# Gate scores from raw rows, one-hot tiles on one engine, shares behind the first slot, gathers four ahead

**Profile.** One profiled execution on the slowest core, in us unless ns is written; L12 is line 12 of the kernel. 1 busy time (PEld: TensorE's weight loads), 2 busy tenths in 40 slices (PEclk: granted clock), 3 DMA queues, 4 the chain that ended last, 5 costly groups with the idle time before them and its releaser, 6 DMA issues. The chain is left out here.

```text
span 2105.3 us, 38588 instructions
## 1 busy us (share of the span) xinstructions
PE 1774.0 (84%) x12936; PEld 1662.2 (79%) x12936; DVE 1431.0 (68%) x2666; ACT 1082.7 (51%) x1814; POOL 624.5 (30%) x407
## 2 busy tenths in 40 slices
PE   6897796889894649799999976999996788379997
PEld 4796695888894545699999975999994578379997
DVE  4663764787686475899999974556654398646664
ACT  2333332677783314576776743666663243246764
POOL 0110211464451000233242202444440055124443
PEclk9999896899997779899999976999998899579998
DMA  1220224367622220100000041444212121424432
GB/s 53 83 69 26 75 69 151 113 202 224 185 39 49 88 90 7 48 29 28 15 27 14 15 153 38 145 145 126 45 25 51 46 70 41 150 66 107 138 79 52
DMA packets 54087, 167.16 MB, mean 79 GB/s; under 512 B 7122, under 2 KB 34130, under 8 KB 46386
## 3 DMA queue, kind: packets, MB, share of 16 engines
q1 hardware_dynamic: 29986, 134.93, 18.3%
q0 software_dynamic: 18240, 24.92, 6.9%
q10 hardware_dynamic: 5776, 6.24, 0.8%
HBM read 144.17 MB, written 23.28 MB: 80 GB/s over the span
## 5 line engine op out<-in xcount | busy, mean ns | idle before, releaser
L1608 PE MATMUL mix_pup<-mix_rows_t,mix_up 128*128 128x128 f32 x4432 | 518.7, 278 | 11.7 <-ACT mix_rows_t L1666 11.7
L1608 PEld LDWEIGHTS mix_pup<-mix_rows_t,mix_up 128*128 128x128 f32 x4432 | 511.2, 194 | 13.7 <-ACT mix_rows_t L1666 13.7
L1899 DVE TENSOR_TENSOR mix_down<-mix_w_down,mix_down 128x2048 fp32r<-128x2048 f32 (+1 forms) x95 | 206.2, 2170 | 172.0 <-ACT mix_down L1699 172.0
L1967 POOL DMA_INDIRECT slot_out<-mix_y,mix_ids x95 | 153.9, 1620 | 393.1 <-ACT mix_y L1673 264.0
L1958 POOL DMA_INDIRECT mix_rows<-slot_rows,mix_ids x95 | 205.2, 2160 | 88.8 <-PE mix_prow L1594 47.3
L57 PE MATMUL mix_pout<-mix_down,mix_h_t 128*128 128x256 f32 x702 | 207.9, 296 | 2.7 <-ACT mix_y L1673 1.5
L59 PE MATMUL mix_pout<-mix_down,mix_h_t 128*128 128x256 f32 x702 | 200.0, 285 | 0.0
L58 PE MATMUL mix_pout<-mix_down,mix_h_t 128*128 128x256 f32 x702 | 200.0, 285 | 0.0
L1524 ACT COPY mix_up<-mix_w_up 128x1800 f32 (+2 forms) x95 | 160.5, 1689 | 67.4 <-issue 66.5
L1034 ACT CAST heads_att_t<-heads_turned 128x512 fp32r<-128x512 f32 (+1 forms) x352 | 132.1, 462 | 108.3 <-PE heads_turned L982 108.3
L1699 ACT CAST mix_down<-mix_w_down 128x2048 fp32r (+1 forms) x95 | 167.5, 1763 | 22.4 <-PE mix_pout L59 20.5
(11 more groups left out here) (339 smaller groups left out, 3869.2 us busy)
## 6 DMA issues: line engine op xcount, KB each, us to landing
mix_w_down<-in_w_down SPq DMA_DIRECT2D x24, 1024.0 KB
mix_w_up<-in_w_up SPq DMA_DIRECT2D x16, 1028.0 KB, 5.3
mix_w_up<-in_w_up SPq DMA_DIRECT2D x8, 2048.0 KB, 7.8
att_adj<-in_adj_rows SPq DMA_DIRECT2D x22, 704.0 KB, 4.0
mix_w_up<-in_w_up SPq DMA_DIRECT2D x8, 1536.0 KB, 6.6
spread_adj<-in_adj_t SPq DMA_DIRECT2D x11, 704.0 KB, 4.1
heads_mask<-in_adj_rows SPq DMA_DIRECT2D x11, 704.0 KB, 4.0
gat_adj<-in_adj_t SPq DMA_DIRECT2D x11, 704.0 KB, 4.0
```

The costliest lines, as they stand in the source:

```text
L1608: ins = pe.matmul(pup[b][k][:, (m - m0) * P:(m - m0 + 1) * P], up[u][:, w:w + P], rows_t[u][:, c, :], start=(c == 0), stop=(c == DC - 1))
L1899: dve.tensor_tensor(low[:, :].unsqueeze(1), weights.down[:, bass.ds(own_side, 1), 0:KH * D], high[:, :].bitcast(F32).unsqueeze(1), ALU.sub ...
L1967: pool.indirect_dma_start(out=acc[:, :], out_offset=bass.IndirectOffsetOnAxis(ap=ids[:, j:j + 1], axis=0), in_=y[u][:, :], in_offset=None, ...
```

**Starting point.**

| | us |
|---|---|
| median of the timed runs | 2095.21 |
| profiled execution, its time / its span | 2107.74 / 2105.3 |
| PE, DVE, ACT, POOL busy in the span | 1774.0, 1431.0, 1082.7, 624.5 |
| mix0, in the span: stage begins, first up product | 326.45, 380.54 |
| mix1, in the span: `ids` written, first up product | 1279.79, 1293.51 |
| mix2, PE busy between 1900 and 2087 | 187.00 of 187.00 |
| mix1, PE busy between 1310 and 1560 | 250.00 of 250.00 |
| mix0, PE busy 400 to 500 / 500 to 600 | 92.95 / 88.81 of 100 |

**Task.**

```python
xn = layernorm(x)                       # no gain, no offset
logits = xn @ Wg (+ bg in mix0)         # 16, 8 and 8 experts
best two experts; shares = their softmax weights
y = sum(share_k * expert_k(xn))         # expert: 256 -> 1024, 1024, 768 -> 256
x = x + y                               # mix0: x + layernorm(xn + y) * gamma + beta
```

**Change tried.** Each gate matrix is centred once in the first stage (its column means subtracted), so that raw x times the centred gate, scaled by the row's inverse deviation, gives the scores. The normalised rows are now written by ScalarE after its copies for scoring. Scores stay in two PSUM tiles and are scaled on VectorE in two batches; the gate bias of mix0 is added there and not by a product. Both halves of the one-hot tile come from VectorE; the product for the row numbers starts with its first half. The shares are computed after VectorE's first weight copy, and their product follows the up products of slot 0. ScalarE waits for the shares at the first result instead of before the slots. Four buffers hold gathered rows, so the PE loop has four slots in its body. The addition of the offset to x in mix0 is one GpSimd operation ahead of the gathers, where 11 stood between them.

```diff
...
+        @block.tensor
+        def _(pe):
+            pe.wait_ge(made, 3)
+            pe.wait_ge(gates_in, 16 * len(EXPERTS))
+            for n, E in enumerate(EXPERTS):
+                for c in range(DC):
+                    ins = pe.matmul(sums[:, n * P:n * P + E], g.ones[:, :], raw[n][:, c, :], start=(c == 0), stop=(c == DC - 1))
+            ins.then_inc(summed, 1)
...
+            dve.wait_ge(summed, 1)
+            for n, E in enumerate(EXPERTS):
+                dve.scalar_tensor_tensor(g.gates[n][:, :, :], each(sums[:, n * P:n * P + E], DC), -1.0 / D,
+                                         raw[n][:, :, :], ALU.mult, ALU.add).then_inc(made, 1)
+            dve.wait_ge(made, 9)
...
         @block.tensor
         def _(pe):
-            pe.wait_ge(loaded, 16 * n_loads)
...
             def turn(a):
                 bank, i = turned[a % 3], ORDER[a]
-                pe.wait_ge(rows_ready, a + 1)
                 if a > 2:
                     pe.wait_ge(xt_ready, a - 2)
                 for c in range(DC):
-                    ins = pe.transpose(bank[:, c * P:(c + 1) * P], xn[:, i, c * P:(c + 1) * P], g.ident[:, :])
+                    ins = pe.transpose(bank[:, c * P:(c + 1) * P], g.x[:, i, c * P:(c + 1) * P], g.ident[:, :])
...
             def score(a):
+                part = int(a >= SCORES[1][0])
+                at_col = (a - SCORES[part][0]) * E
                 pe.wait_ge(xt_ready, a + 1)
-                if a > 1:
-                    pe.wait_ge(logits_ready, a - 1)
                 for c in range(DC):
-                    ins = pe.matmul(plog[a % 2][:, 0:E], xtb[a % 3][:, c, :], wg[:, c, :],
-                                    start=(c == 0), stop=(c == DC - 1 and bg is None))
-                if bg is not None:
-                    ins = pe.matmul(plog[a % 2][:, 0:E], g.ones[0:1, :], bg[:, :], start=False, stop=True)
+                    ins = pe.matmul(plog[part][:, at_col:at_col + E], xtb[a % 3][:, c, :], wg[:, c, :],
+                                    start=(c == 0), stop=(c == DC - 1))
                 ins.then_inc(scored, 1)
...
-            def per_slot(out, moving, count):
+            def per_slot(out, moving, count, begun):
                 for k in range(2):
+                    pe.wait_ge(*begun[k])
                     for i in range(NT):
                         m = rows_of(i)
                         ins = pe.matmul(out, in_row[0:m, k, i, :], moving(m, k * NT + i),
                                         start=(k == 0 and i == 0), stop=(k == 1 and i == NT - 1))
                 ins.then_inc(count, 1)
...
-            pe.wait_ge(spread, 2)
-            pe.wait_ge(in_row_dve, 1)
-            pe.wait_ge(in_row_pool, NT)
-            per_slot(pid[:, 0:W], lambda m, ki: token_col[0:m, ki, :], ids_found)
-            pe.wait_ge(shares_spread, 1)
-            per_slot(pshare[:, 0:2 * W], lambda m, ki: share_col[0:m, :, ki, :], shares_found)
+            per_slot(pid[:, 0:W], lambda m, ki: token_col[0:m, ki, :], ids_found, [(spread, 1), (spread, 2)])
...
             def turn_rows(t):
-                j, s, u = t
-                pe.wait_ge(rows_in[u], 16 * (s + 1))
+                j, s, u, q, r = t
+                pe.wait_ge(rows_in[r], 16 * (q + 1))
...
+                    ins = pe.transpose(prow[:, c * P:(c + 1) * P], rows[r][:, c * P:(c + 1) * P], g.ident[:, :])
+                ins.then_inc(rows_turned, 1)
...
@@ -1626,31 +1658,34 @@
                 if prev is None:
                     turn_rows(t)
                 go_up(t)
+                if prev is None:
+                    per_slot(pshare[:, 0:2 * W], lambda m, ki: share_col[0:m, :, ki, :], shares_found,
+                             [(shares_spread, 1), (shares_spread, 1)])
                 if not is_last(t):
-                    turn_rows(following(t))
+                    turn_rows(after(t))
                 if prev is not None:
                     go_down(prev)
 
-            go_down(tiles(pe, S, body))
+            go_down(slots_by_four(pe, S, body))
...
-            act.wait_ge(root_asked, 1)
-            act.activation(root[:, 1, :], root[:, 0, :], ACT.Sqrt).then_inc(root_ready, 1)
-            for a in range(NT + 2):
-                if a < NT:
-                    act.wait_ge(turn_ready, a + 1)
-                    if a > 2:
-                        act.wait_ge(scored, a - 2)
-                    act.copy(xtb[a % 3][:, :, :], turned[a % 3][:, 0:D].rearrange("p (c n) -> p c n", c=DC)) \
-                       .then_inc(xt_ready, 1)
-                if a > 1:
-                    act.wait_ge(scored, a - 1)
-                    act.copy(logits[:, ORDER[a - 2], :], plog[a % 2][:, 0:E]).then_inc(logits_ready, 1)
-                for k0, k1 in GROUPS:
-                    if a == k1 + (k1 < NT):
-                        act.wait_ge(rows_ready, a)
-                        act.dma_start(tok_tiles[:, k0:k1, :], xn[:, k0:k1, :]).then_inc(tok_stored, 16)
+            for a in range(NT):
+                if a == (2 if known else 8):
+                    act.wait_ge(root_asked, 1)
+                    act.activation(root[:, 1, :], root[:, 0, :], ACT.Sqrt).then_inc(root_ready, 1)
+                act.wait_ge(turn_ready, a + 1)
+                if a > 2:
+                    act.wait_ge(scored, a - 2)
+                act.copy(xtb[a % 3][:, :, :], turned[a % 3][:, 0:D].rearrange("p (c n) -> p c n", c=DC)) \
+                   .then_inc(xt_ready, 1)
+            act.wait_ge(rstd_ready, 1)
+            for k0, k1 in GROUPS:
+                for i in range(k0, k1):
+                    act.activation(xn[:, i, :], g.x[:, i, :], ACT.Identity, bias=nudge[:, i:i + 1], scale=rstd[:, i:i + 1]) \
+                       .then_inc(rows_ready, 1)
+                act.wait_ge(rows_ready, k1)
+                act.dma_start(tok_tiles[:, k0:k1, :], xn[:, k0:k1, :]).then_inc(tok_stored, 16)
...
                 j, s, u = t
+                if isinstance(j, int) and j == 0:
+                    act.wait_ge(shares_ready, 1)
                 act.wait_ge(down_used[u], s + 1)
                 act.wait_ge(y_added[u], 16 * s)
                 act.mul(y[u][:, :], pout[:, 0:D], slot_share[:, bass.ds(j, 1)]).then_inc(y_ready, 1)
...
-            if gated:
-                act.wait_ge(shares_ready, 1)
             last = tiles(act, S, body)
...
-            for i in ORDER:
-                dve.tensor_scalar(xn[:, i, :], g.x[:, i, :], mv[:, i, 0:1], rstd[:, i:i + 1],
-                                  ALU.subtract, ALU.mult).then_inc(rows_ready, 1)
-
-            found = []
-            for a in range(NT + 1):
-                if a < NT:
-                    dve.wait_ge(logits_ready, a + 1)
+            dve.scalar_tensor_tensor(nudge[:, :], mv[:, :, 0], -1.0, rstd[:, :], ALU.mult, ALU.mult).then_inc(rstd_ready, 1)
+
+            for a0, a1 in SCORES:
+                dve.wait_ge(scored, a1)
+                for b0, b1 in ((a0, 1), (1, a1)) if a0 == 0 else ((a0, a1),):
+                    i0, i1 = ORDER[b0], ORDER[b1 - 1] + 1
+                    part = plog[int(a0 > 0)][:, (b0 - a0) * E:(b1 - a0) * E].rearrange("p (n e) -> p n e", e=E)
+                    done[0] += 1
+                    dve.tensor_tensor(logits[:, i0:i1, :], part, over(rstd[:, i0:i1], E), ALU.mult).then_inc(step, 1)
+                dve.wait_ge(step, done[0])
+                if gate_bias is not None:
+                    for b0, b1 in ((a0, 1), (1, a1)) if a0 == 0 else ((a0, a1),):
+                        i0, i1 = ORDER[b0], ORDER[b1 - 1] + 1
+                        done[0] += 1
+                        dve.tensor_tensor(logits[:, i0:i1, :], logits[:, i0:i1, :], each(gate_bias[:, 0:E], i1 - i0),
+                                          ALU.add).then_inc(step, 1)
+                    dve.wait_ge(step, done[0])
+                top = done[0]
+                for a in range(a0, a1):
                     done[0] += 1
                     dve.max(best[:, ORDER[a], :], logits[:, ORDER[a], :]).then_inc(step, 1)
-                    found.append(done[0])
-                if a > 0:
-                    i = ORDER[a - 1]
-                    dve.wait_ge(step, found[a - 1])
+                for a in range(a0, a1):
+                    dve.wait_ge(step, top + a - a0 + 1)
                     done[0] += 1
-                    dve.max_index(at[:, i, :], best[:, i, :], logits[:, i, :]).then_inc(step, 1)
-                if a == 2:
-                    dve.wait_ge(step, done[0])
+                    dve.max_index(at[:, ORDER[a], :], best[:, ORDER[a], :], logits[:, ORDER[a], :]).then_inc(step, 1)
+                if a0 == 0:
+                    dve.wait_ge(step, done[0] - (a1 - 1))
                     last = at[:, NT - 1, 0:2]
                     done[0] += 1
                     dve.tensor_scalar(last, last, g.past_end[:, NT - 1:NT], None, ALU.add).then_inc(step, 1)
...
-
-            dve.sem_inc(spread, 1)
...
+            done[0] += 1
```

(173 more changed lines are left out.)

1 line of the change is left out of this document (removed).

**Outcome.** The kernel now needs 2.7% less time.

The changed kernel takes 2037.18 us, the median of 4 runs (2035.89 to 2042.4), where the kernel before took 2095.25 us beside it: a ratio of 0.9726, 95% interval 0.9707 to 0.9746, or 58.1 us faster. The range forecast was 2040 to 2068.

A forecast was written before the change was run, and what follows sets the result against it. TensorE has no idle time in the later mixtures' slots, so only the three heads and the first mixture's gather waits can move: 23 + 8 + 12 - 1.5 = 41.5 us gained, so 2053 us, range 2040 to 2068.

The forecast's parts named there:

- the gathers of the first mixture: Slots of the first mixture: four buffers remove TensorE's 18.2 us of gather waits, counted as 12 us.
- the shares: Heads of the two later mixtures: moving the shares' product and ScalarE's wait saves only idle TensorE time, about 2.5 us each.
- the earlier scores: Head of the last mixture: raw x starts turns 6.5 us earlier, less about 3 for square root and batches: 3.5 us.
- The first stage: First stage: four transfers ahead of x and small products make it 1.5 us longer.
- the margin: Slots of the first mixture: 12 us counted of 18.2 us waited, because ScalarE and VectorE are nearly as loaded.
- The one-hot tile: Head of the last mixture: both halves on VectorE let the product end near 1845 instead of 1850.5: 5.5 us.
- The head of the first mixture: Head of the first mixture: about 6 us net without the bias product, about 5 from one-hot, less 3: 8 us.
- The one-hot part: Head of the first mixture: worth about 5 us; GpSimd's long addition ahead of the gathers may take back 3.
- The strongest way to slower: Later mixtures: GpSimd's early gathers delay result additions, 0.9 us a slot over 58 slots, about 2106 us; slower has chance 0.03.

**Why the prediction was wrong.**

The direction was right and the time was not: 58.1 us were gained where 41.5 were counted, and the time fell 2.8 us below the range. The waits that would go were named rightly; three sizes in the sum were wrong, all too small: the gathers of the first mixture (12 us counted, 17.0 measured), the shares (5 us counted, 12.9 measured) and the earlier scores (3.5 us counted in the last mixture, 5.85 in the trace).

The main cause of the speed-up is that TensorE stands idle less long in the heads of the three mixtures, and no longer for the gathers of the first one: its idle time in the trace fell from 331.3 to 285.0 us. Its busy time fell too, from 1774.0 to 1753.8 us, as the products of the gate bias went and others ran at a higher granted clock. Putting single parts back shows the sizes: gathers two ahead cost 17.0 us (2054.14 against 2037.18 us), scores that wait for the inverse deviations 15.7 us (2052.84 us), the shares and ScalarE's wait for them ahead of the slots 12.9 us (2050.12 us), and GpSimd's half of the one-hot tile 8.9 us (2046.12 us). Together that is 54.5 of 58.1 us; by the ratios to the kernel before, which was timed beside each run, the four are 15.1, 13.4, 9.6 and 6.3 us, 44.4 in all. The single offset addition, put back, goes 4.3 us the other way. The rest is the net of parts not tried alone, among them the bias product, the product for the row numbers that starts with the first half of the one-hot tile, and the first stage (2.65 us longer).

- **The gathers of the first mixture, counted at 12 us of the 18.2 us that TensorE waited: mis-sized.** The reason given for the margin was that ScalarE and VectorE were nearly as loaded as TensorE. They were not the limit: with four gathers ahead TensorE was busy 220 of 220 us in those slots, with ScalarE at 197.6 and VectorE at 186.4. The slots shortened by 21.7 us, more than the waits: TensorE's granted clock was 1.00 throughout, where before, behind waits, it was 0.84 and 0.66 in two stretches of ten microseconds and products took longer. The depth alone was worth 17.0 us in timed runs and 14.7 us in the trace. The prediction also put the waits down to slots with GpSimd's offset addition between gathers. In the trace before, only 5 of the 11 waits, 6.6 us, lay there, and 11.6 us behind the last addition. With the addition back in those slots and four gathers ahead, TensorE was busy 119.13 of 120 us; with two ahead and no addition there, it again waited 7 times for gathers, 10.6 us. What mattered was the depth.
- **The shares, counted as 2.5 us in each of the two later mixtures and nothing in the first: mis-sized, and the larger half was named but not priced.** Of the 12.9 us the place of the product was 2.7 us (2039.90 us with the product alone put back), which is not clear of the spread between runs; 10.2 us were ScalarE's wait for the shares. In the last mixture that wait kept two weight copies of 1.47 us back until 9.7 us after the row numbers, and the copy of the turned rows, which the first up products need, stood behind them. The prediction gave the wait no price of its own and said of the product only that it comes back behind the first up products. There it took 2.62 us instead of 4.90, since the granted clock was 1.00 of full (2.4 GHz) and 0.50 ahead of them (1.2 GHz).
- **The scores, counted at 3.5 us in the last mixture: mis-sized.** The 6.5 us of earlier start were seen rightly; 3 us were taken off for the square root and for choosing experts in batches. In the trace the choice came 5.85 us earlier: TensorE's turns and scores kept their pace of 1.17 us a tile past the square root, and the batches took little. With the first turn held until the inverse deviations were known, the kernel took 15.7 us more and the choice came 3.1, 8.0 and 6.3 us later in the three mixtures, so the early start is most of this part.
- **The one-hot tile, counted at 5.5 us in the last mixture: right.** The product for the row numbers came 5.73 us closer to the choice of experts there.
- **The head of the first mixture, counted at 8 us: 11.1 us in the trace, from terms that missed both ways.** For the bias product, the earlier start and the batches 6 us were counted; the choice of experts came 9.3 us earlier (24.21 us after the stage's start before, 14.87 after). The one-hot part, counted at 5 us less 3 for GpSimd's one long addition, brought nothing, since a small VectorE operation stood for 5.99 us beside that addition. From the row numbers to the second slot it took 1.7 us less, where nothing was counted for the shares. The run with the addition back in 11 pieces among the slots took 2032.88 us, 4.3 us less than the change.
- **The first stage, counted as 1.5 us longer: 2.65 us.**
- **A cost that was not counted.** The normalised rows are written after the scores, and in the second mixture GpSimd's first gather waited until they were stored: it was issued 2.48 us after the row numbers, where before it was 0.54 us after them.
- **The strongest way to slower did not happen.** It was that GpSimd's early gathers delay the additions of results and the later mixtures lengthen by 0.9 us a slot. From the second slot's up products of the last mixture to the end the trace took 232.7 us before and 234.8 after, 2.1 us more in all.

**What to carry to other kernels.**

When an engine is busy in all but its waits, a wait removed counts in full; a margin for other engines belongs in the sum only if their busy time in that stretch would pass the new period. In a head, follow each engine's own order from the first wait to the first main operation: a wait placed at the top of an engine's program holds back everything behind it, needed or not. Gather depth counted in slots is not the lead in time: with two ahead, one gather was issued only 4.6 us before TensorE was ready for its rows, with slots of 6.7 us, because GpSimd's program put an addition of results in front of it and that addition waited 4.53 us. From issue to landing a gather of the first mixture took 5.1 us in the median in that run and 8.1 us at most. So ask when a gather is issued, and set the depth by that and by the latest landing.

**What the hardware showed that was not expected.**

GpSimd's addition over 128x2816 numbers took 6.11 us as one operation, and a VectorE operation on 128x16, 0.17 us without it, lasted 5.99 us beside it and ended with it; with the addition cut in 11 pieces and placed elsewhere it was 0.17 us. The Trainium skill, page "SBUF — State Buffer", section "Who interferes with whom", says that a VectorE instruction with two inputs in SBUF contends with a GpSimd instruction that reads SBUF, and calls such contention an exclusive lock in which the order of issue decides who is blocked. The trace agrees: GpSimd's addition began 0.15 us earlier, and the VectorE operation stood for 5.99 of its 6.11 us. In 11 pieces of 128x256 among the slots, with gathers four ahead, the same addition took 1.30 to 2.79 us a piece, 2.76 in the median, far more in sum than 6.11 us, and was still the cheaper place: TensorE was busy 119.13 of 120 us beside it.

TensorE's granted clock made a second difference: in the last mixture the shares' product took 4.90 us ahead of the first up products, at 0.50 of full, and 2.62 us behind them, at 1.00. There the second slot's up products then ran at 0.76 and took 7.25 us, 1.63 more than before; whether the two belong together is not shown. In the slots of the first mixture removed waits gave back clock as well as time: 0.84 and 0.66 in two stretches before, 1.00 throughout after.
